# A node table in DRAM for the last two stages of a graph network

## The diff under test

A DRAM table `Xfull` with a row for each node replaces `X1`. Ten transfers, issued by ScalarE while the first tables of the sort are made, copy `x` into it. Layer 2 scatters its result rows over it by node id, with two indirect transfers a group from GpSimd in place of SyncE's store; only the last edge of a destination has the node's id, the other rows get an id beyond the table and are dropped by the bounds check. Before its first gather GpSimd waits in layer 2 for the copies. The message stage gathers both rows from `Xfull` and reads no `end_of`; the dense stage loads `Xfull` in place of `x` and gathers only messages.

```diff
-    X1 = dram("X1", [EDGES + 1, D], F32)
+    Xfull = dram("Xfull", [FULL_ROWS, D], F32)
...
+                @block.scalar
+                def _(act):
+                    each = N_NODES // COPIES
+                    for k in range(COPIES):
+                        act.dma_start(Xfull[k * each:(k + 1) * each, :], x[k * each:(k + 1) * each, :]).then_inc(copied, 16)
...
                         if first_layer:
                             pipelined(sp, [(load_rows, 0), (load_keys, TURN - 2), (store, TURN + 7)], GROUPS, SLOTS)
-                        else:
-                            pipelined(sp, [(store, TURN + 7)], GROUPS, SLOTS)
...
-                        pipelined(pool, [(gathers, 0)], GROUPS, SLOTS)
+                        def scatter(g, s, i):
+                            pool.wait_ge(res_made, g + 1)
+                            pool.sem_inc(apart, 1)
+                            for j in range(GT):
+                                pool.indirect_dma_start(
+                                    out=Xfull, out_offset=bass.IndirectOffsetOnAxis(ap=put_g[:, s, j:j + 1], axis=0),
+                                    in_=res[:, s, j, :], in_offset=None,
+                                    bounds_check=N_NODES - 1, oob_is_err=False).then_inc(stored[s], 16)
+
+                        if first_layer:
+                            pipelined(pool, [(gathers, 0)], GROUPS, SLOTS)
+                        else:
+                            pool.wait_ge(copied, 16 * COPIES)
+                            pool.sem_inc(apart, 1)
+                            pipelined(pool, [(gathers, 0), (scatter, TURN + 7)], GROUPS, SLOTS)
+                            for s in range(SLOTS):
+                                pool.wait_ge(stored[s], 16 * GT * len(range(s, GROUPS, SLOTS)))
...
                             if reached(i, 1):
-                                dve.wait_ge(stored[s], 16 * i)
+                                dve.wait_ge(stored[s], (16 if first_layer else 16 * GT) * i)
+                            if not first_layer:
+                                dve.tensor_copy(put_g[:, s, :], put[:, bass.ds(g * GT, GT)])
...
-                    def first_gathers(g, s, i):
+                    def gathers(g, s, i):
                         pool.wait_ge(idx_made, g + 1)
...
                         for j in range(GT):
                             for q in range(2):
                                 pool.indirect_dma_start(
-                                    out=found[:, s, j, q:q + 1], out_offset=None, in_=end_of,
-                                    in_offset=bass.IndirectOffsetOnAxis(ap=flat[:, s, j, q:q + 1], axis=0)).then_inc(found_in[s], 16)
-                        for j in range(GT):
-                            pool.indirect_dma_start(
-                                out=xin[:, s, j, 0, :], out_offset=None, in_=x,
-                                in_offset=bass.IndirectOffsetOnAxis(ap=idx[:, s, j:j + 1], axis=0)).then_inc(x_in[s], 16)
-
-                    def second_gathers(g, s, i):
...
-                    pipelined(pool, [(first_gathers, 0), (second_gathers, 1)], GROUPS)
+                                    out=xin[:, s, j, q, :], out_offset=None, in_=Xfull,
+                                    in_offset=bass.IndirectOffsetOnAxis(ap=idx[:, s, j, q:q + 1], axis=0)).then_inc(x_in[s], 16)
+
+                    pipelined(pool, [(gathers, 0)], GROUPS)
...
-                            sp.dma_start(xt[:, s, :, :], x[bass.ds(g * (NT * P), NT * P), :].rearrange("(j p) d -> p j d", p=P)).then_inc(x_in[s], 16)
+                            sp.dma_start(xt[:, s, :, :], Xfull[bass.ds(g * (NT * P), NT * P), :].rearrange("(j p) d -> p j d", p=P)).then_inc(x_in[s], 16)
...
-                    pipelined(pool, [(gathers, 0), (message_gathers, 2), (bias, 5)], STEPS)
+                    pipelined(pool, [(message_gathers, 2), (bias, 5)], STEPS)
```

More of the change, by code:

```diff
@@ L32 @@
 NO_ROW = EDGES
+SPARE_ROW = PAD_KEY + 1
+FULL_ROWS = N_NODES
+COPIES = 10
 G = 256
@@ L91, in build @@
         ends = sb("ends", [P, TILES, 3], I32)
+        own_dst = sb("own_dst", [P, TILES], I32)
+        spare = sb("spare", [P, TILES], I32)
+        put = sb("put", [P, TILES], I32)
+        copied = sem("x_copied")
         def reached(v, n):
@@ L177, in _ @@
                     sp.dma_start(H1[NO_ROW:NO_ROW + 1, :], zrow[:, :]).then_inc(z_out, 16)
-                    sp.dma_start(X1[NO_ROW:NO_ROW + 1, :], zrow[:, :]).then_inc(z_out, 16)
                     sp.dma_start(by_dst[0:1, :], sentinel[:, 0:2]).then_inc(z_out, 16)
@@ L187, in _ @@
                     pool.memset(headsel[:, :, :], 1.0)
+                    pool.iota(spare[:, :], pattern=[[P, TILES]], base=0, channel_multiplier=1)
                     pool.iota(iota_t[:, :], pattern=[[1, NODE_TILES]], base=0, channel_multiplier=0,
@@ L346, in _ @@
                     sp.wait_ge(table_up, 17)
-                    sp.wait_ge(z_out, 64)
+                    sp.wait_ge(z_out, 48)
+                @block.scalar
[3 more added lines that the diff above has]
+                        act.dma_start(Xfull[k * each:(k + 1) * each, :], x[k * each:(k + 1) * each, :]).then_inc(copied, 16)
             snap = sb0("snap", [P, 2, 2, NODE_TILES])
@@ L485, in gat @@
                 found = t("found", [P, SLOTS, GT, 2], I32)
+                put_g = t("put_g", [P, SLOTS, GT], I32)
+                at_end = t("at_end", [P, TILES])
                 idx = t("idx", [P, SLOTS, GT, 3], I32)
@@ L524, in gat @@
                          "scanned", "out_turned", "out_read", "r_made", "exp_made", "res_made"))
-                target = H1 if first_layer else X1
                 with nc.Block() as block:
@@ L542, in store @@
                             sp.wait_ge(res_made, g + 1)
-                            sp.dma_start(target[bass.ds(g * G, G), :].rearrange("(j p) d -> p j d", p=P), res[:, s, :, :]).then_inc(stored[s], 16)
+                            sp.dma_start(H1[bass.ds(g * G, G), :].rearrange("(j p) d -> p j d", p=P), res[:, s, :, :]).then_inc(stored[s], 16)
                         if first_layer:
                             pipelined(sp, [(load_rows, 0), (load_keys, TURN - 2), (store, TURN + 7)], GROUPS, SLOTS)
-                        else:
-                            pipelined(sp, [(store, TURN + 7)], GROUPS, SLOTS)
-                        for s in range(SLOTS):
-                            sp.wait_ge(stored[s], 16 * len(range(s, GROUPS, SLOTS)))
+                            for s in range(SLOTS):
+                                sp.wait_ge(stored[s], 16 * len(range(s, GROUPS, SLOTS)))
                     @block.gpsimd
@@ L586, in prepare @@
                                 dve.tensor_scalar(idx[:, s, :, 0:2], rows[:, s, :, :], float(N_NODES - 1), None, ALU.min)
+                                dve.tensor_copy(own_dst[:, bass.ds(g * GT, GT)], rows[:, s, :, 1])
                                 dve.tensor_scalar(parts[:, s, :, :, 0], rows[:, s, :, :], 7, None, ALU.arith_shift_right)
@@ L700, in _ @@
                         dve.memset(acc[:, :, :, :], 0.0)
+                        if not first_layer:
+                            dve.tensor_tensor(at_end[:, :], ends[:, :, 1], spare[:, :], ALU.is_equal)
+                            dve.tensor_scalar(spare[:, :], spare[:, :], float(SPARE_ROW), None, ALU.add)
+                            dve.drain()
+                            dve.tensor_tensor(own_dst[:, :], own_dst[:, :], spare[:, :], ALU.subtract)
+                            dve.drain()
+                            dve.tensor_tensor(own_dst[:, :], own_dst[:, :], at_end[:, :], ALU.mult)
+                            dve.drain()
+                            dve.tensor_tensor(put[:, :], own_dst[:, :], spare[:, :], ALU.add)
                         dve.drain()
@@ L853, in build @@
             ones_r = t("ones_r", [1, P], F32R)
[L854 to L857, removed]
+            idx = t("idx", [P, UN, GT, 2], I32)
             att = t("att", [P, 2, GT, P], F32R)
@@ L878, in build @@
             gs_ps = [ps(f"gs_ps{j}") for j in range(GT)]
-            rows_in, found_in, x_in, x1_in, stored = ([sm(f"{n}{s}") for s in range(UN)] for n in (
-                "rows_in", "found_in", "x_in", "x1_in", "stored"))
+            rows_in, x_in, stored = ([sm(f"{n}{s}") for s in range(UN)] for n in ("rows_in", "x_in", "stored"))
             (idx_made, stats_made, root_made, normed, turned, hT_made, attT_made, hid_summed, hid_made, msg_summed, msg_made,
@@ L947, in prepare @@
                         if reached(i, 1):
[L948 to L954, removed]
+                            dve.wait_ge(x_in[s], 32 * GT * i)
+                        dve.tensor_scalar(idx[:, s, :, :], rows[:, s, :, 0:2], float(N_NODES - 1), None, ALU.min).then_inc(idx_made, 1)
                     def stats(g, s, i):
-                        dve.wait_ge(x1_in[s], 32 * GT * (i + 1))
+                        dve.wait_ge(x_in[s], 32 * GT * (i + 1))
```

(17 more changed lines are left out.)

## The computation

```python
h = relu(layernorm(x))
h = gat_conv(h, src, dst, W1, al1, ar1, residual=False)     # layer 1
x = x + gat_conv(h, src, dst, W2, al2, ar2, residual=True)  # layer 2

h = relu(layernorm(x))
hid = relu(concat(h[src], h[dst], edge_attr) @ mW1 + mb1)   # messages, per edge
agg = segment_sum(hid @ mW2 + mb2, src)
u = relu(concat(h, agg) @ uW1 + ub1)                        # dense, per node
x = x + h + u @ uW2 + ub2
```

## Where the time went without the edit

| what | us |
|---|---|
| time, median of 2 runs | 3665.72 (3663.56 and 3667.88) |
| the profiled execution's own time (the run of the two that its span fits) | 3667.88 |
| its span | 3667.1 |
| TensorE busy in the span | 3301.0 (90%) |
| VectorE busy | 2929.0 (80%) |
| GpSimd busy | 2571.2 (70%) |
| ScalarE busy | 1864.9 (51%) |

### Profiler output for the unedited kernel

The page is one execution under the profiler, slowest core; times in us unless marked ns, Lnnn a source line. Parts: engine busy times, 40 slices in busy tenths (PEclk is TensorE's granted clock), DMA queues, the critical chain, the costliest instruction groups (busy, mean ns, idle before and its releaser), DMA issues. The chain is left out here.

```text
span 3667.1 us, 67290 instructions
## 1 busy us (share of the span) xinstructions
PE 3301.0 (90%) x19146; PEld 2548.3 (69%) x19146; DVE 2929.0 (80%) x8585; ACT 1864.9 (51%) x3759; POOL 2571.2 (70%) x2403
## 2 busy tenths in 40 slices
PE   3799658899969999669999997999999999999999
PEld 0355324444435545359999997899999999999998
DVE  7899648888858877747666664889899999898998
ACT  0366448888724434324444443555555555555554
POOL 2266577777448888377777771888787878787875
PEclk8999868888878888779999999999999999999999
DMA  2000012222223433223222232333333333333332
GB/s 61 4 4 4 9 53 76 76 75 76 59 81 112 112 109 112 68 56 88 86 86 81 86 86 67 98 101 101 100 100 100 100 101 104 99 100 100 103 100 75
DMA packets 312116, 293.92 MB, mean 80 GB/s; under 512 B 126182, under 2 KB 262079, under 8 KB 312029
## 3 DMA queue, kind: packets, MB, share of 16 engines
q1 hardware_dynamic: 204381, 162.15, 14.2%
q0 software_dynamic: 107648, 130.77, 13.3%
HBM read 317.09 MB, written 104.86 MB: 115 GB/s over the span
## 5 line engine op out<-in xcount | busy, mean ns | idle before, releaser
L1221 POOL DMA_INDIRECT u_xt<-X,u_idx x391 | 395.1, 1010 | 213.4 <-issue 114.8
L1230 POOL DMA_INDIRECT u_gb<-GS,u_idx x391 | 447.4, 1144 | 119.0 <-issue 108.3
L1341 ACT ACTIVATE u_xn<-u_xt,u_nmr,u_rstd 128x256 f32<-128x256 f32 x391 | 214.1, 594 | 396.7 <-DVE u_nmr L1271 390.2
L563 POOL DMA_INDIRECT g_xin<-in_x,g_idx x300 | 319.1, 1064 | 105.2 <-issue 90.2
L563 POOL DMA_INDIRECT g_xin<-H,g_idx x200 | 248.7, 1244 | 131.6 <-DVE g_idx L590 71.2
L801 PE MATMUL g_F_ps<-g_hT,w 128*128 128x256 f32 x800 | 297.1, 536 | 28.0 <-ACT g_hT L738 27.8
L1289 DVE SCALAR_TENSOR_TENSOR u_uT_lo<-u_uT_ps,u_uT_hi 128x512 fp32r<-128x512 f32 x391 | 251.5, 685 | 72.8 <-ACT u_uT_hi L1347 72.3
L917 POOL DMA_INDIRECT m_found<-end_of,m_flat x200 | 191.0, 955 | 127.3 <-issue 50.6
L1321 ACT ACTIVATE u_gb<-ub1r 128x512 f32<-128x512 f32 x391 | 225.5, 624 | 91.8 <-DVE u_ua L1301 81.3
L1347 ACT ACTIVATE u_uT_hi<-u_uT_ps 128x512 fp32r<-128x512 f32 x391 | 212.8, 596 | 109.8 <-PE u_uT_ps L1379 104.4
L1368 PE MATMUL u_U_ps<-uw_hi,u_hT_lo 128*128 128x512 f32 x782 | 262.5, 417 | 6.5 <-DVE u_hT_lo L1283 6.5
(11 more groups left out here) (213 smaller groups left out, 9038.0 us busy)
## 6 DMA issues: line engine op xcount, KB each, us to landing
u_xt<-in_x SPq DMA_DIRECT2D x195, 256.0 KB
out_dram<-u_ot SPq DMA_DIRECT2D x195, 256.0 KB
GS<-m_gs SPq DMA_DIRECT2D x50, 512.0 KB, 4.1
H<-g_res SPq DMA_DIRECT2D x50, 256.0 KB, 2.2
X<-g_res SPq DMA_DIRECT2D x50, 256.0 KB, 2.1
u_xt<-X,u_idx POOLq DMA_INDIRECT x391
u_gb<-GS,u_idx POOLq DMA_INDIRECT x391
g_xin<-in_x,g_idx POOLq DMA_INDIRECT x300, 2.8
```

What stands on the lines that cost most here:

```text
L563: pool.indirect_dma_start(out=xin[:, s, j, q, :], out_offset=None, in_=source, in_offset=bass.IndirectOffsetOnAxis(ap=idx[:, s, j, q:q + 1 ...
L1221: pool.indirect_dma_start(out=xt[:, s, j, :], out_offset=None, in_=X1, in_offset=bass.IndirectOffsetOnAxis(ap=idx[:, s, 0, j:j + 1], axis= ...
L1230: pool.indirect_dma_start(out=gb[:, s, j, :], out_offset=None, in_=GS, in_offset=bass.IndirectOffsetOnAxis(ap=idx[:, s, 1, j:j + 1], axis= ...
L1341: last = act.activation(xn[:, s % 2, j, :], xt[:, s, j, :], ACT.Identity, scale=rstd[:, j:j + 1], bias=nmr[:, j:j + 1])
```

## On the chip

The kernel now needs 4.4% more time.

The changed kernel takes 3828.77 us (median of two runs, 3828.70 and 3828.84) against 3665.72 us: 163 us more, a ratio of 1.0441 with a 95% interval from 1.0411 to 1.0471. The profiled execution took 3828.84 us, its span is 3827.0 us.

What follows compares the result with a forecast made beforehand. The prediction took GpSimd to set layer 2's pace, where the change adds transfers. From 3665.7 us it added 140 for scatters, took off 15 for shorter stage starts and added 5 for the copy: 3795 us, range 3750 to 3855.

Steps and rivals of the forecast that it cites:

- GpSimd as layer 2's pace: Layer 2: GpSimd sets the pace, its 294 gathers idle almost only for issue; 9.3 us for a group's six.
- 140 us for the scatters, all on the path: Layer 2: 100 added scatters on GpSimd, priced between 125 and 155 us, taken as 140 us, all on the path.
- The strongest way to a time that is not slower: Layer 2: TensorE at about 0.8 clock is the limit, scatters fit GpSimd's idle time; 3655 us; chance of faster 0.03.
- Fewer transfers later buy only shorter starts, 15 us: Message and dense stages: TensorE is busy nearly throughout, so fewer GpSimd transfers only shorten the starts, saving 15 us.
- 5 us for the copy, since it has the whole sort and layer 1 to finish in: Before layer 2: the 51.2 MB copy has the sort and layer 1 to finish in, so costs 5 us.
- The one doubt of the forecast: Copy's issue: it costs more than 5 us if ScalarE is held up while issuing the copies; no size given.

## Review

### Why the prediction held in sum and failed in its parts

The forecast was 3795 us, 130 us more than before, made of 140 us for scatters, less 15 us for shorter starts, plus 5 us for the copy. The time came out at 3829 us, inside the range, but the three terms measured 115, 41 and 90 us. Two misses of 25 us in the good direction and one of 85 us in the bad one left 34 us: that the sum stayed inside the range is luck. (The rest of the difference, 4 us less between the sort's first scatter and layer 2, was not looked into.) The main causes are thus two: a hundred more transfers on the engine that already paced layer 2 (115 us), and the copy of the node table in the way of the weights (90 us).

**GpSimd as layer 2's pace: held.** The forecast argued from GpSimd's gathers, which waited for nothing but issue, that two more transfers a group would lengthen the layer. With the scatters taken out and layer 2's rows stored by SyncE into a table that nothing reads, the layer went from 620 back to 507 us and the kernel to 3713.8 us. With all scatters kept and two gathers a group replaced by a load of SyncE, which brings rows of other nodes, so that GpSimd issued six transfers a group again, it took 508.5 us and the kernel 3717.5 us. So it is the count of transfers on this engine, not their kind, their landing or VectorE's new index work.

**140 us for the scatters, all on the path: 115 us.** The price was right. From the layer's first gather to its last, 78 of the 100 scatters lie between the gathers; that stretch grew from 459.6 to 564.7 us, 1.35 us a scatter. The other 22 came behind the last gather, where the pipeline was running out anyway, and cost 10 us together (45.4 to 55.5 us from the last gather to the next stage). The step that missed is "all of it on the path": what lags behind the pacing work by ten groups is partly drained in the tail.

**The strongest way to a time that is not slower, TensorE as layer 2's true limit: it was not.** Had it been, moving gathers off GpSimd could not have taken the layer from 620 to 508.5 us. TensorE's lower clock, 0.77 in the longer layer, went with the wait: with six transfers a group it was 0.83 again.

**Fewer transfers later buy only shorter starts, 15 us: 41 us.** The reason held, TensorE fills those stages, and 729 us less work on GpSimd gave 41 us. The size was short. In the message stage TensorE's first transposes came 21.7 us after the first load instead of 36.8, and by 100 us into the stage TensorE had done 21 us more work (74.6 against 53.2 us busy), part of it at a higher clock: 0.68 granted in the first 50 us, 0.51 before. In the dense stage 8 us came in the first 50 us; the remaining 10 us are spread over its 196 steps, and what gave them was not tried.

**5 us for the copy, since it has the whole sort and layer 1 to finish in: 90 us.** This is the step that failed. The copy was asked whether it would be done in time, and not who needs the DMA engines meanwhile. The one doubt of the forecast, that ScalarE is held up by issuing it, didn't come true: ten issues took 0.61 to 0.67 us each. The copy moves 51.2 MB, the last transfer lands 157.6 us after its issue, and from 20 to 180 us the DMA engines are 97% busy. The weights are loaded in that time, and VectorE needs them ahead of the sort's second pass, which scatters the edges. It came to its product with them 19.5 us earlier than before, waited 92.1 us, and the product took 18.6 us instead of 2.8, while GpSimd cast the weights; so the table of ends was stored at 225.6 us instead of 136.5. Two lines from the views of two weight tiles in the changed kernel, loads by SyncE (shortest/median/longest ns of the issue, first and last start), show that even the issue stood still, for 55 and 97 us:

```profile
L344 SPq DMA_DIRECT2D mw_full<-in_L_gnn_mW x1: 55522/55522/55522, 29.4 to 29.4; - x1
```

```profile
L345 SPq DMA_DIRECT2D uw_full<-in_L_gnn_uW x1: 96896/96896/96896, 85.0 to 85.0; - x1
```

The copy's place decides what it hits. Issued once the weights were in, it cost 28 us, through the store of the table of ends, which landed 29.7 us after its issue instead of 2.1. Issued by SyncE at the start of the second pass, with the weights and that store out of its way, it cost 94 us of that pass (last scatter at 526.7 instead of 432.4 us), because the sort's scatters landed up to 105 us after their issue and VectorE waited 96.7 us for them. In each place what was awaited beside the copy came late.

Why so small transfers fare so badly can be counted. The copy's 960 packets hold 53 KB each, and 4.0% of 16 engines over 3827 us is 2449 us of engine time, by estimate 2.55 us a packet. Two lists of DMA queues (packets, MB, share of the engines' time) show what came through beside it: from 30 to 180 us of the changed kernel the copy in queue 10 and the weights in queue 1, and from 200 to 300 us of the run with the copy in the second pass the copy in queue 1 and the scatters in queue 0.

```profile
q10 hardware_dynamic: 899, 48.32, 96.6%
q1 hardware_dynamic: 900, 0.84, 1.9%
```

```profile
q1 hardware_dynamic: 592, 31.74, 99.3%
q0 software_dynamic: 592, 0.09, 0.6%
```

Both times one packet of the other queue came through for each packet of the copy, however small it was. Behind the copy (310 to 400 us) 63 scatters made 1984 packets, some 32 each, so that a tile of 128 edges, with a scatter to each of two tables, makes four for each of 16 engines. In the second list a packet of the copy took 2.68 us (99.3% of 16 engines over 100 us, by 592); four are 10.7 us, and the twelve tiles from 188.59 to 306.28 us began 10.7 us apart on average. The Trainium skill, on the page "DMA: Bandwidth & Descriptors", section "Queues, rings and completion order", says that each DMA engine takes turns between the queues that have work, one whole packet at a time. The trace agrees, with 899 to 900 and 592 to 592 packets. Smaller pieces of the copy were not tried, so what they would gain is open.

### What to carry to other kernels

Work that moves from a stage where an engine has slack into one where that engine sets the pace costs its full price there and saves almost nothing at its old place; count the transfers of the pacing engine, and take off those that fall into the tail. A bulk copy "in the background" isn't free because it ends in time: list every transfer that some engine waits for while it runs, and expect these to come late by tens of microseconds. Where such a copy is needed, look for a stretch as long as the copy in which no engine waits for a transfer; no run here tried one.

### What the runs showed of the hardware

One stream of ten DRAM to DRAM transfers, of 5000 KB each, kept the DMA engines 97 to 100% busy, at 310 to 324 GB/s, until it ended. Beside it other queues got one packet through for each of its packets of 53 KB: 900 packets of weights, 0.84 MB in all, beside 899 from 30 to 180 us, and 592 of the scatters beside 592 from 200 to 300 us of the kernel with the copy in the sort's second pass. A 195.5 KB store that took 2.1 us alone landed after 29.7 us beside it, and scatters of 128 short rows, 2.1 us alone, had a median of 62.4 us. The indirect transfers that GpSimd issued took 0.94 to 2.4 us each in layer 2, and the gathers' mean fell from 1.24 to 1.13 us when scatters stood between them, while the scatters took 1.40 us. Two instructions of a group were drawn out before (1.58 and 2.36 us) and after (1.67 and 2.35 us); that the scatters took delays which gathers had before is likely, and not shown.
